# DLRM tower on one core: high parts first in the split products, and a reordered, more finely divided last turn

### What is the reference?

```python
e = jnp.stack([tbl_0[ids[:, 0]], ..., tbl_25[ids[:, 25]]], axis=1)
v = jnp.concatenate([r_dense_proj[:, None, :], e], axis=1)
z = jnp.einsum('bnd,bmd->bnm', v, v)[:, rows, cols]      # rows, cols = triu_indices(27, k=1)
h = jnp.concatenate([r_dense_proj, z, r_dense_proj], axis=1)
h = jnp.maximum(h @ W_top1 + b_top1, 0.0)
h = jnp.maximum(h @ W_top2 + b_top2, 0.0)
y = h @ W_top3
```

### What does the change do?

In all turns each layer's matmuls with the high part of the activations come first and those with the low part last, with the wait for the low part between them; the number of matmuls stays the same. The rest concerns the last turn alone:

- VectorE turns and picks the first tile's products ahead of keeping any group of gathered vectors, and keeps one group, the fourth of five, where it kept the first, third and fifth. ScalarE keeps the other four, and does the activation of layer 2 of turn 6 after them.
- Layer 3 of turn 6 comes after two parts of the second tile's `gram`; the dense matmuls of layer 1 come one place earlier, and those of its last quarter stand in place of the second `keep_running(10)`. The first, `keep_running(20)`, stays.
- Picking of the second tile is divided: ScalarE takes 14 of 27 places, from the end of the first turning on, and VectorE 13.
- Quarters 2 and 3 of layer 1 have PSUM banks of their own and are handed to ScalarE and VectorE one by one. The halves of layer 2 lie in two banks, and their activations are done by ScalarE and VectorE side by side.
- The last layer 3 is done as four quarters of 64 samples, in four output partitions, so that copy and store take 4 x 64 numbers instead of 1 x 256.

```diff
@@ -168,8 +172,16 @@
...
         row_ps = pb("row_ps", [P, 512])
-        def h1_bank(turn, bank):
-            return row_ps[:, :].rearrange("p (o b) -> p o b", b=UB) if turn == TURNS - 1 and bank == 1 else h1_ps[:, :, :]
+        def h1_out(turn, o):
+            if turn == TURNS - 1 and o >= 2:
+                return row_ps[:, 0:UB] if o == 2 else gram_ps[:, 0:UB]
+            return h1_ps[:, o % 2, :]
+        def h2_out(turn, o):
+            return gram_ps[:, 2 * UB:3 * UB] if turn == TURNS - 1 and o == 1 else h2_ps[:, o, :]
         h2_ps = pb("h2_ps", [P, C2, UB])
@@ -245,7 +260,7 @@
         def dve_keeps(turn, k):
-            return turn == TURNS - 1 and k >= len(groups_in(turn)) and k % 2 == 1
+            return turn == TURNS - 1 and k == len(groups_in(turn)) + 3
         def kept_count(on_dve, turn, k):
@@ -288,6 +303,7 @@
...
         y_rows = y.rearrange("(t b) o -> t o b", b=UB)
+        y_quarters = y.rearrange("(t q b) o -> t q (o b)", q=NQ, b=Y)
         TILE = [slice(u * P, (u + 1) * P) for u in range(U)]
@@ -428,17 +444,22 @@
...
                 pe.wait_ge(pairs_picked, tile + 1)
+                if tile == TILES - 1:
+                    pe.wait_ge(first_picked, 1)
                 wait_bank(pe, "X", turn, u)
...
                 last.then_inc(pairs_made, 1)
-            def products(out, w_hi, w_lo, x_hi, x_lo, start, stop):
-                nc.tensor.matmul(out, w_hi, x_lo, start=start, stop=False, skip_group_check=True)
+            def with_high(out, w_hi, w_lo, x_hi, start):
+                nc.tensor.matmul(out, w_hi, x_hi, start=start, stop=False, skip_group_check=True)
                 nc.tensor.matmul(out, w_lo, x_hi, start=False, stop=False, skip_group_check=True)
-                return nc.tensor.matmul(out, w_hi, x_hi, start=False, stop=stop, skip_group_check=True)
+            def with_low(out, w_hi, x_lo, stop):
+                return nc.tensor.matmul(out, w_hi, x_lo, start=False, stop=stop, skip_group_check=True)
             def layer1_dense(turn, bank):
@@ -449,10 +470,15 @@
...
                     pe.wait_ge(h1_low, turn * BANKS1 + bank)
-                for o in (2 * bank, 2 * bank + 1):
-                    rows_o = slice(o * P, (o + 1) * P)
-                    products(h1_bank(turn, bank)[:, o % 2, :], w1s_hi[:, rows_o], w1s_lo[:, rows_o], dense_hi[:, :], dense_lo[:, :],
-                             o % 2 == 0, False)
+                layer1_dense_of(turn, 2 * bank)
+                if turn < TURNS - 1 or bank == 0:
+                    layer1_dense_of(turn, 2 * bank + 1)
+            def layer1_dense_of(turn, o):
+                rows_o = slice(o * P, (o + 1) * P)
+                with_high(h1_out(turn, o), w1s_hi[:, rows_o], w1s_lo[:, rows_o], dense_hi[:, :],
+                          o % 2 == 0 or turn == TURNS - 1 and o == 3)
+                with_low(h1_out(turn, o), w1s_hi[:, rows_o], dense_lo[:, :], False)
             def layer1(turn, bank):
@@ -465,12 +491,15 @@
...
                     pe.wait_ge(pairs_high, (turn + 1) * U)
+                rows_o = slice(o * P, (o + 1) * P)
+                out = h1_out(turn, o)
+                for c in range(NC):
+                    with_high(out, w1p_hi[:, c, rows_o], w1p_lo[:, c, rows_o], pairs_hi[:, c, :], False)
+                if o == 0:
                     pe.wait_ge(pairs_low, (turn + 1) * U)
-                rows_o = slice(o * P, (o + 1) * P)
                 for c in range(NC):
-                    last = products(h1_bank(turn, o // 2)[:, o % 2, :], w1p_hi[:, c, rows_o], w1p_lo[:, c, rows_o],
-                                    pairs_hi[:, c, :], pairs_lo[:, c, :], False, c == NC - 1)
-                if o % 2 == 1:
+                    last = with_low(out, w1p_hi[:, c, rows_o], pairs_lo[:, c, :], c == NC - 1)
+                if o % 2 == 1 or turn == TURNS - 1 and o == 2:
                     last.then_inc(h1_made, 1)
@@ -482,14 +511,48 @@
...
                 pe.wait_ge(h1_high, turn * BANKS1 + bank + 1)
+                layer2_high(turn, 2 * bank)
+                layer2_high(turn, 2 * bank + 1)
                 pe.wait_ge(h1_low, turn * BANKS1 + bank + 1)
                 for o in range(C2):
-                    rows_o = slice(o * P, (o + 1) * P)
-                    for c in (2 * bank, 2 * bank + 1):
-                        last = products(h2_ps[:, o, :], w2_hi[:, c, rows_o], w2_lo[:, c, rows_o], h1_hi[:, c, :],
-                                        h1_lo[:, c, :], c == 0 and o == 0, c == C1 - 1)
+                    layer2_low(turn, o, 2 * bank)
+                    last = layer2_low(turn, o, 2 * bank + 1)
                     if bank == BANKS1 - 1:
                         last.then_inc(h2_made, 1)
+            def layer2_high(turn, c):
+                for o in range(C2):
+                    rows_o = slice(o * P, (o + 1) * P)
+                    with_high(h2_out(turn, o), w2_hi[:, c, rows_o], w2_lo[:, c, rows_o], h1_hi[:, c, :],
+                              c == 0 and (o == 0 or turn == TURNS - 1))
+            def layer2_low(turn, o, c):
+                return with_low(h2_out(turn, o), w2_hi[:, c, o * P:(o + 1) * P], h1_lo[:, c, :], c == C1 - 1)
+            def last_layer2():
+                turn = TURNS - 1
+                done = turn * BANKS1
+                layer2_from(turn, 0)
+                for n, c in enumerate((2, 3)):
+                    pe.wait_ge(h1_high, done + 2 + n)
+                    layer2_high(turn, c)
+                    if c == 2:
+                        pe.wait_ge(h1_low, done + 2)
+                        for o in range(C2):
+                            layer2_low(turn, o, c)
+                pe.wait_ge(h1_low, done + 3)
+                for o in range(C2):
+                    layer2_low(turn, o, 3).then_inc(h2_made, 1)
+            def last_layer3():
+                for c, kept in enumerate((h2_kept, h2_kept_dve)):
+                    pe.wait_ge(kept, (TURNS - 1) * C2 + 1 if c == 0 else 1)
+                    for q in range(NQ):
+                        last = nc.tensor.matmul(h1_ps[q * Q:q * Q + 1, 0, 0:Y], w3s[:, c:c + 1],
+                                                h2_t[:, c, q * Y:(q + 1) * Y], start=c == 0, stop=c == C2 - 1)
+                last.then_inc(y_made, 1)
             def keep_running(n):
@@ -579,22 +642,22 @@
...
                 transpose_group(turn, k)
+            layer1_dense(turn, 0)
+            gram(turn, 1, 0)
+            layer1_dense(turn, 1)
+            gram(turn, 1, 1)
             layer3(turn - 1)
-            gram(turn, 1, 0)
-            layer1_dense(turn, 0)
-            gram(turn, 1, 1)
-            layer1_dense(turn, 1)
             gram(turn, 1, 2)
...
             tile_pairs(turn, 1)
-            keep_running(10)
+            layer1_dense_of(turn, 3)
             layer1_pairs(turn, 0)
             layer1_pairs(turn, 1)
-            layer2(turn)
-            layer3(turn)
+            last_layer2()
+            last_layer3()
         @block.scalar
@@ -658,7 +721,7 @@
...
                 two = slice(2 * bank, 2 * bank + 2)
-                nc.scalar.activation(h1_hi[:, two, :], h1_bank(turn, bank), ACT.Relu).then_inc(h1_high, 1)
+                nc.scalar.activation(h1_hi[:, two, :], h1_ps[:, :, :], ACT.Relu).then_inc(h1_high, 1)
             def relu2(turn):
@@ -673,6 +736,29 @@
...
                 act.dma_start(y_rows[turn, :, :], y_row).then_inc(y_out, 16)
+            def pick_first():
+                act.wait_ge(first_turned, 1)
+                act.wait_ge(pairs_made, TILES - 2)
+                nc.scalar.copy(pairs_b[U - 1][:, 0:FIRST * KD].rearrange("p (n k) -> p n k", k=KD),
+                               bass.AP(gram_b, PITCH, [[GRAM, P], [PITCH + 1, FIRST], [PITCH, KD]])).then_inc(first_picked, 1)
+            def last_relu1(o):
+                act.wait_ge(h1_made, (TURNS - 1) * BANKS1 + o)
+                nc.scalar.activation(h1_hi[:, o, :], h1_out(TURNS - 1, o), ACT.Relu).then_inc(h1_high, 1)
+            def last_relu2():
+                act.wait_ge(y_out, (TURNS - 1) * 16)
+                act.wait_ge(h2_made, (TURNS - 1) * C2 + 1)
+                nc.scalar.activation(h2_t[:, 0, :], h2_ps[:, 0, :], ACT.Relu, bias=b2s[:, 0:1]).then_inc(h2_kept, 1)
+            def give_last_y():
+                act.wait_ge(y_made, TURNS)
+                nc.scalar.copy(h2_t[:, 0, 0:Y], h1_ps[:, 0, 0:Y]).then_inc(y_kept, 1)
+                act.wait_ge(y_kept, TURNS)
+                act.dma_start(y_quarters[TURNS - 1, :, :], h2_t[0:P:Q, 0, 0:Y]).then_inc(y_out, 16)
             def keep_look_ups(turn):
@@ -735,16 +821,18 @@
...
             raise_dense(turn)
-            relu2(turn - 1)
             for k in range(n, 2 * n):
                 keep_group(turn, k)
+            relu2(turn - 1)
             give_y(turn - 1)
             keep_pairs(turn, 0)
+            pick_first()
             keep_pairs(turn, 1)
             relu1(turn, 0)
-            relu1(turn, 1)
-            relu2(turn)
-            give_y(turn)
```

(32 more changed lines are left out.)

### What does the profiler show before the change?

How to read it: one execution, slowest core, us unless ns; L and a number is a source line. 1 busy time by engine, 2 the same in 40 slices (tenths; PEclk the granted TensorE clock), 3 DMA queues, 4 the chain that set the end, 5 groups by cost and what they waited for, 6 DMA issues and landing times.

```text
span 376.8 us, 13800 instructions
## 1 busy us (share of the span) xinstructions
PE 338.4 (90%) x6302; PEld 311.7 (83%) x6302; DVE 257.2 (68%) x258; ACT 120.3 (32%) x201; POOL 261.8 (69%) x280
## 2 busy tenths in 40 slices
PE   0665767999999998999999999999999998999896
PEld 0665657998889987899989989898989997898795
DVE  3998839997759937594659937792869925851431
ACT  3676336222223240234223240423132330422212
POOL 6777778777777777777777777777777777776000
PEclk9999969999999999999999999999999999999999
DMA  6999953431423325232533325232433223121000
GB/s 186 247 243 243 216 143 107 107 83 51 127 80 85 79 57 136 71 79 54 123 86 80 83 58 131 75 78 57 122 85 93 68 76 104 52 56 52 4 3 0
DMA packets 18080, 36.55 MB, mean 97 GB/s; under 512 B 5638, under 2 KB 7310, under 8 KB 18022
## 3 DMA queue, kind: packets, MB, share of 16 engines
q0 software_dynamic: 8704, 17.84, 19.1%
q1 hardware_dynamic: 9302, 17.82, 18.6%
q10 hardware_dynamic: 16, 0.01, 0.0%
HBM read 35.64 MB, written 0.01 MB: 95 GB/s over the span
## 4 chain that ended last, share of the span: by engine, by line
PE 83%; DMA 6%; ACT 4%; issue 4%; DVE 2%; SPq 1%; ACTq 0%; DVEq 0%
PE vec_ps L391 20%; PE vec_ps L393 18%; PE gram_ps L423 13%; PE h_ps L439 8%; PE vec_ps L408 7%; PE h_ps L440 6%; PE h_ps L441 6%; DMA table_raw<-tbl 6%; PE h_ps L502 2%; ACT vecs L636 2%; PE vec_ps L433 1%; PE h_ps L497 1%; ACT vecs L652 1%; ACT table_hi L603 1%; DVE select L788 1%
## 5 line engine op out<-in xcount | busy, mean ns | idle before, releaser
L366 POOL DMA_INDIRECT rows<-tbl,index x272 | 260.9, 959 | 84.0 <-issue 81.4
L788 DVE TENSOR_TENSOR select<-ids,row_ps 125x1024 fp32r<-125x1024 int32 (+1 forms) x144 | 178.6, 1299 | 3.7 <-DMA ids<-ids_matrix 3.7
L391 PE MATMUL vec_ps<-select,table_hi 125*128 125x256 f32 x624 | 158.1, 293 | 21.4 <-DVE table_lo L771 15.9
L393 PE MATMUL vec_ps<-select,table_lo 125*128 125x256 f32 x624 | 153.8, 284 | 1.2 <-issue 1.2
L391 PEld LDWEIGHTS vec_ps<-select,table_hi 125*128 125x128 f32 x624 | 119.5, 192 | 27.5 <-issue 20.8
L393 PEld LDWEIGHTS vec_ps<-select,table_lo 125*128 125x128 f32 x624 | 120.3, 193 | 1.4 <-issue 1.4
L423 PE MATMUL gram_ps<-vecs 128*27 128x27 f32 x4096 | 54.3, 194 | 10.8 <-issue 7.6
L423 PEld LDWEIGHTS gram_ps<-vecs 128*27 128x27 f32 x4096 | 44.7, 105 | 23.0 <-issue 12.4
L636 ACT COPY vecs<-vec_ps 128x512 f32<-128x512 f32 x36 | 29.2, 811 | 96.0 <-PE vec_ps L393 96.0
L839 DVE STREAM_TRANSPOSE gram_b<-gram_ps 128x864 f32<-128x864 f32 x16 | 17.3, 1081 | 45.8 <-PE gram_ps L423 45.8
L652 ACT COPY vecs<-vec_ps 128x512 f32<-128x512 f32 (+1 forms) x69 | 41.7, 657 | 12.3 <-PE vec_ps L408 12.3
(11 more groups left out here) (67 smaller groups left out, 280.3 us busy)
## 6 DMA issues: line engine op xcount, KB each, us to landing
ids<-ids_matrix SPq DMA_DIRECT2D x36, 240.0 KB
rows<-tbl,index POOLq DMA_INDIRECT x272, 2.6
table_raw<-tbl SPq DMA_DIRECT2D x6, 480.0 KB
table_raw<-tbl SPq DMA_DIRECT2D x4, 600.0 KB
dense_t<-dense_by_dim SPq DMA_DIRECT2D x8, 128.0 KB
w1p<-w_pairs SPq DMA_DIRECT2D x1, 672.0 KB
ids<-ids_matrix SPq DMA_DIRECT2D x36, 10.0 KB
w2s<-w SPq DMA_DIRECT2D x1, 512.0 KB
```

Source lines behind the costliest of these rows:

```text
L366: nc.gpsimd.indirect_dma_start(out=rows[r][:, v * D:(v + 1) * D], out_offset=None, in_=gather_tables[v][:, :], in_offset=bass.IndirectOffs ...
L391: nc.tensor.matmul(half, table_hi[m][:, c, :], chosen, start=c == 0 and i == 0, stop=False, skip_group_check=True)
L393: last = nc.tensor.matmul(half, table_lo[m][:, c, :], chosen, start=False, stop=c == STEPS[group] - 1, skip_group_check=True)
L788: nc.vector.tensor_tensor(select[:, k % SELECT_RING, 0:half, :], ids[slot][:, i:i + 1, :].broadcast_to([KV, half, UB]), numbers, ALU.is_eq ...
```

### What were the times without the change?

| what | value |
|---|---|
| time, median of 3 runs | 378.13 us (377.44 to 381.71) |
| the profiled execution: its time, its span | 378.57 us, 376.8 us |
| PE busy | 338.4 us (90%), 6302 matmuls |
| DVE, ACT, POOL busy | 257.2, 120.3, 261.8 us |

### What happened to the run time?

The edit saved 1.2% of the run time.

| | before | after |
|---|---|---|
| time, median of 20 runs each | 379.35 us (377.04 to 381.71) | 374.81 us (371.86 to 377.58) |
| after to before | | 0.988, 95% interval 0.9857 to 0.9904 |
| the profiled execution: time, span | 378.57 us, 376.8 us | 377.58 us, 375.8 us |

The kernel became 4.5 us faster by the medians (3.6 to 5.4 us by the interval). The profiled execution after the change was the slowest of its twenty, 2.8 us above their median. What made it slow lies in the turns before the last, and the last turn is read here on a clock of its own: its zero is the end of the last turn's first `gram`, which is where PE begins the 18 turnings of the gathered vectors, at 351.04 us in the trace before and at 353.49 after.

A forecast was written before the change was run, and what follows sets the result against it. The prediction took TensorE to bound the kernel, with VectorE and ScalarE also in the last turn's chain. Its terms summed to 3.25 us, 378.13 less that being 374.9; it predicted 374.8 us, 373.4 to 376.3.

The forecast's parts named there:

- The second gram ends 1.2 us sooner: Last turn, second tile's gram: turnings ahead of keeping start it 0.95 us earlier; dense products leave, layer 3 enters; gain about 1.2.
- Dividing the picking of the second tile's products between ScalarE and VectorE brings about nothing: Last turn, second tile: saves VectorE some 0.35 us, but 20 filler matmuls (2.59) last as long as turning and picking; about 0.
- Layer 1 starts on the high part, 0.6 us sooner: Last turn, layer 1: it needs not wait for the low part, 0.56 us after the high one; gain 0.6 us.
- The stall between the halves of layer 2 goes, 0.2 us: Last turn, layer 2: the stall between its two halves goes; gain 0.2 us.
- The two activations side by side, 0.45 us: Last turn, layer 2's activations (0.85 us): they run side by side on two engines; gain 0.45 us.
- Layer 3 in four column groups, 0.65 us: Last layer 3 (1.04 us): four column groups should take about 0.4, overlapping like gram's small matmuls; gain 0.65 us.
- The copy gains 0.15 us: End of the last turn, the copy after layer 3: gain 0.15 us.
- The forecast danger: Layers 1 and 2 at the end: lower granted clock would double their 7.7 us, time about 382.5 us; given little chance.
- high parts first bring nothing in the earlier turns: Turns before the last: no layer matmul waits for a low part, so high parts first should bring nothing.

### Why was the prediction right, and where its sizes were off?

**The main cause.** The kernel became faster because the last turn's critical path became shorter: from the end of its first gram to the end of the run it took 25.76 us before and 22.31 us after, 3.45 us of the 4.5 us between the medians (379.35 and 374.81 us). The largest single part is the order of work behind that gram (the first of two that TensorE makes in the last turn). VectorE used to copy three groups of gathered vectors first and turned the products after them, at 2.70 us behind the gram, and TensorE could start the second gram only after that; with the turning first the second gram starts at 3.16 us instead of 4.41. With that order put back, together with the groups that VectorE copies and the places of layer 3 and of the dense products, and all else as changed, the start was at 4.46 us and this stretch of the end 1.2 us longer (23.49 us). With the last turn's changes alone, and the earlier turns as before, the stretch was 22.42 us and the kernel took 0.9937 of the time before (0.9898 to 0.9976). So the last turn is shown to be a cause, and within it the order. The gains of layer 2 and of its two activations (0.39 and 0.36 us) are read from the traces and weren't tried singly.

**What the prediction said.** It forecast 374.8 us, with 3.25 us gained, all of it in the last turn. That the time came out at 374.81 us is luck: the kernel before measured 379.35 us beside it and not 378.13, and the change brought 4.5 us. It gave a time within 1% of before a chance of 0.58 and a gain of over 1% a chance of 0.38, and the less likely one came (1.2%). For the last turn the sum was right, 3.25 against 3.45 us, partly because errors cancelled: the terms up to layer 3 came 0.8 us above their forecast, and the end behind it 0.6 us below. Term by term:

- *The second gram ends 1.2 us sooner.* It ended 1.67 us sooner. The wait ahead of it shrank by 1.25 us, where 0.95 was forecast; the step that was mis-sized is the end of the copying of gathered vectors, put at 3.4 us behind the first gram, which came at 3.05 (VectorE's copy ended at 356.54, counted from 353.49). As the prediction said, both engines get there at nearly the same time: the four copies on ScalarE ended at 356.40. It took the copying as the limit, though; TensorE's own turnings and six dense matmuls fill the 3.16 us by themselves, so that by an estimate from this trace a still earlier copy could bring 0.2 us at most, the 0.17 us for which a weight load waited. Weaving layer 3 in and the dense products out gained 0.42 us, where 0.25 was forecast; the traces hold stops of TensorE of 0.2 to 0.3 us in this stretch, before as well as after.
- *Dividing the picking of the second tile's products between ScalarE and VectorE brings about nothing, as 20 filler matmuls (their result isn't used) last as long.* It brought 0.2 to 0.3 us. With the pick undivided layer 1 began 3.81 us behind the second gram, against 3.49 to 3.64 in four traces with it divided, since the pick then ended together with the filler and not ahead of it. That this run was no longer from the first gram to the end (22.33 us) is chance: the trace after the change has a stop of 0.23 us in its second gram, and this one has none. The step had left out that VectorE is still lowering the first tile's pairs (0.56 us) when the gram ends. With 14 filler matmuls the next turnings started 2.22 us behind the gram instead of 2.59, and the run from the gram on was 0.1 us shorter.
- *Layer 1 starts on the high part, 0.6 us sooner.* The stage between the gram and layer 1 became 0.87 us shorter, 0.55 us of it with the pick undivided (4.36 to 3.81), which is this term. The mechanism is the one forecast: before, TensorE started at 365.16 us, after VectorE's low part; after, it starts 0.04 us behind ScalarE's high part, while VectorE begins the low one.
- *The stall between the halves of layer 2 goes, 0.2 us.* Layers 1 and 2 took 0.39 us less up to the activation. Part of that is the forecast stall, part is that the first half of layer 2 can be activated one matmul before the last.
- *The two activations side by side, 0.45 us.* 0.36 us.
- *Layer 3 in four column groups, 0.65 us.* 0.59 us: 1.04 us became 0.45. The Trainium skill, page "TensorE: Matmul & The Clock Gate", section "Part 3: Packing small matmuls", says that small matmuls in different parts of the array run at the same time; the 16 records of this layer within 0.45 us, where 4 took 1.04, agree.
- *The copy gains 0.15 us.* This is the step that failed most. The copy did become 0.15 us shorter (0.36 to 0.21), but the prediction left out the store behind it: its issue grew from 0.21 to 0.60 us, and from the copy's start to the end of the run it took 2.34 us instead of 1.91, a loss of 0.43 us where a gain of 0.15 was forecast. With layer 3, copy and store put back to one row, and all else as changed, the stretch from the first gram on was only about 0.1 us longer (22.39 us). Dividing the last layer was worth next to nothing. The Trainium skill, page "DMA: Bandwidth & Descriptors", section "Anatomy of one DMA", which treats DMAs issued from GpSimd, has a small DMA's time as a nearly fixed cost in which making the descriptors is small. It can't be carried over to this store, issued from ScalarE: its issue alone took 0.39 us more for 8 packets instead of 2.

The forecast danger, that the clock would fall with the second block of filler matmuls gone, did not come: the granted clock was 1.00 in every stretch of the last turn, also with only 14 filler matmuls.

**What stays open: the other 1.1 us.** The prediction said that high parts first bring nothing in the earlier turns. The times lean against that, and the traces don't show where it would be. From each kernel's gain in medians the gain in its own last turn can be taken off. What is left is 1.1 us for the whole change (4.54 less 3.45), 0.9 us with high parts first in the earlier turns alone (1.08 less 0.19), 1.4 us with the last layer 3 in one row (4.76 less 3.37) and 1.2 us with 14 filler matmuls (4.97 less 3.79). It is -0.3 us (2.99 less 3.34) with the last turn's part alone, the only one of the five that has low parts first in the earlier turns. All five point the same way, and each by itself lies within the spread of the times or at its edge. With high parts first in the earlier turns alone the kernel took 378.23 us against 379.31, ratio 0.996 (0.992 to 1.000); with that part alone left out the ratio was 0.9937, against 0.988 with all. Against it stand three readings. The one wait of TensorE that ended on a low part ahead of the last `gram`s, 0.9 us at 341 us, is for a PSUM bank, and it is 0.9 us after the change as well. A block of 12 layer 2 matmuls, woven into turn 3, takes 1.62 us before (188.50 to 190.12) and 1.62 after (189.46 to 191.08). And the time from the second tile's turning to the last turn's first gram, about 286 us, differs by as much between executions of one order as between the two orders:

| kernel | order in turns 0 to 6 | from, to (us) | length | PE's stops without a cause | less stops and low clock |
|---|---|---|---|---|---|
| before | low first | 65.15, 351.04 | 285.9 | 4.3 | 279.9 |
| last turn's part alone | low first | 64.32, 352.08 | 287.8 | 4.1 | 282.0 |
| high first in turns 0 to 6 alone | high first | 65.64, 350.43 | 284.8 | 3.4 | 281.4 |
| after | high first | 65.46, 353.49 | 288.0 | 6.3 | 281.7 |
| one row in the last layer 3 | high first | 65.58, 352.51 | 286.9 | 5.0 | 281.9 |
| picking undivided | high first | 64.09, 355.77 | 291.7 | 8.1 | 281.9 |
| gathered vectors copied first again | high first | 63.52, 350.71 | 287.2 | 7.2 | 280.0 |
| 14 filler matmuls | high first | 66.28, 354.13 | 287.9 | 6.1 | 280.1 |

The last column takes off the stops, and 1.7 us where a stretch of 3.41 us at the lower clock fell into it (the first, second, sixth and eighth line). It is 279.9 to 282.0 us for low first and 280.0 to 281.9 for high first: the work itself is no shorter, as far as this shows, with rows of one order 2 us apart. Whether the 1.1 us are chance (3.45 us would be a ratio of 0.991, just outside 0.9857 to 0.9904 and inside the interval of the last turn's part alone), a real gain of the high parts first, or a change in how often TensorE stops that comes with any change of the program, stays open: one profiled execution of each kernel can't tell.

### What carries over to other kernels?

Where one engine does several things after a join, the thing that the bottleneck engine waits for goes first, even if the others then end later: here that was worth 1.2 us with no work removed. For the last piece of a kernel, count up to the end of the run, with the store behind the last copy: 0.6 us saved on TensorE and 0.15 on ScalarE came to between 0.1 and 0.2 us, since the store of four rows instead of one took 0.6 us more from the copy's end to the end of the run. And a gain of some tenths of a microsecond at the end is read from a trace, from a fixed point in it, not from times that spread over 6 us.

### What was not expected of the hardware?

- **Stops of TensorE without a cause.** In all traces TensorE stands still with nothing waited for, mostly inside the gram loops. Some of the stops come in the same place in each trace, others don't, and in the stretch of the table above their sum goes from 3.4 to 8.1 us. PE's waits of this kind in that stretch (total us, times, longest), before:

```profile
PE gram_ps L423 <- issue: 3.1, 3, 1.4
PE vec_ps L393 <- issue: 1.2, 1, 1.2
```

and after:

```profile
PE gram_ps L439 <- issue: 5.0, 7, 1.4
PE vec_ps L409 <- issue: 0.9, 1, 0.9
```

  Their sum differs by up to 4.7 us between these traces, which is of the size by which executions of one kernel differ. The page has instruction transfers among its DMA queues, but what stops TensorE wasn't tried.
- **Low clock early on.** Around 50 us TensorE stands still for 3.0 to 4.8 us in the first gram, in all eight traces, and the granted clock goes to its lower level, 1.2 GHz, during it or within 2 us behind it. In four of the eight traces it fell once more behind 65 us, each time for 3.4 us, in which half the work, 1.7 us, is lost; it never fell in the last turn.
- **The store's issue.** 0.21 us for one row of 1 KB, 0.60 us for four rows of 256 bytes from four partitions. Whether the rows or the partitions cost it wasn't tried.
